# Banded attention on Trainium2: row sums taken as products with padded ones, value products in three groups, and a new order of the queues

### What does this kernel compute?

```python
# L = 1024, D = 128, H = 16, W = 128, E = D // H = 8
def _swa(xn, Wqkv, bqkv, Wp, bp):
...
    scores = jnp.einsum('bhnre,bhnse->bhnrs', qb, kc) / np.float32(np.sqrt(E))
    r = jnp.arange(W)[:, None]
    s = jnp.arange(2 * W)[None, :]
    band = (s >= r + 1) & (s <= r + W)
    first = band & (s >= W)
    mask = jnp.concatenate([first[None], jnp.broadcast_to(band, (nb - 1, W, 2 * W))], axis=0)
    scores = jnp.where(mask[None, None], scores, jnp.float32(-1e+30))
    attn = jax.nn.softmax(scores, axis=-1)
    out = jnp.einsum('bhnrs,bhnse->bhnre', attn, vc)
...
xn = _ln(x, g1, b1)
attn_out = _swa(xn, Wqkv_a, bqkv_a, Wp_a, bp_a)
ssm_out = _linattn(xn, Wqkv_s, bqkv_s, Wo_s, bo_s)
mixed = (attn_out + ssm_out) @ Wo + bo
```

### What was edited?

The row sums of the exponentials are no longer taken by ScalarE's accumulator: 16 more products per block, of `whole` with a padded column block of ones, put them into bank 7 beside the output, already in its layout. VectorE takes the reciprocal of all 128x128 of them and multiplies. The transpose and the copy of the inverse sums are gone. All copies out of bank 6 are ScalarE's. The products of a block are in three groups (`win_before`, `win_weights`, `win_own_values`), which stand between the transposes and scores of the next block; they were in one run before. The queues of TensorE, VectorE, ScalarE and GpSimd are put in a new order, the small parts of the linear attention come one block earlier, and the first hidden products, GELUs and linear products stand ahead of the last parts of the banded stage.

```diff
-        den = sb("den", [P, 2, H0])
-        rdn = sb("rdn", [P, H0])
-        rdT_w = sb("rdT_w", [P, P])
-        red = sb("red", [P, P])
+        rden_w = sb("rden_w", [P, P])
+        ones_pad = sb("ones_pad", [P, 56])
...
+            pool.memset(ones_pad[:, :], 0.0).then_inc(pool_const, 1)
+            pool.wait_ge(pool_const, 6)
+            pool.memset(ones_pad[:, 24:24 + E0], 1.0).then_inc(pool_const, 1)
...
-                for n in range(T + 1):
-                    if n < T:
-                        pad_values(n)
-                    for u in range(4 * n - 3, 4 * n + 1):
-                        if 0 <= u < 4 * T:
-                            win_mask(u)
-                        if u == 4 * (T - 1) - 3:
-                            pool.wait_ge(*den_rec(b, 1))
-                            pool.tensor_copy(lin_rd, z1[:, P:2 * P].rearrange("p (t h) -> p t h", h=H0).unsqueeze(3)
-                                             .broadcast_to([P, T, H0, E0])).then_inc(den_wide.sem, 1)
-                    if 2 <= n < T:
-                        mask_queries(n - 2)
-                    if n == 5:
+                pad_values(0)
+                for n in range(T):
+                    for u in range(4 * n, 4 * n + 3):
+                        win_mask(u)
+                    if n + 1 < T:
+                        pad_values(n + 1)
+                    win_mask(4 * n + 3)
+                    if n == 4:
                         pool.wait_ge(*scan_out(b, 1))
                         pool.tensor_tensor(z2[:, :], z0[:, :], qf[:, :], ALU.mult).then_inc(den_in.sem, 1)
+                    elif n == 6:
+                        pool.wait_ge(*den_rec(b, 1))
+                        pool.tensor_copy(lin_rd, z1[:, P:2 * P].rearrange("p (t h) -> p t h", h=H0).unsqueeze(3)
+                                         .broadcast_to([P, T, H0, E0])).then_inc(den_wide.sem, 1)
+                    if n in (1, 2, 3, 5, 6, 7):
+                        mask_queries(n - 1 - (n > 4))
...
                 def win_whole(u):
                     act.wait_ge(*win_tr(b, u + 1))
                     if u >= 6:
-                        act.wait_ge(*win_pv(b, (u - 6) // 4 + 1))
-                    act.activation(whole[u % 6].rearrange("p j r -> p (j r)"), bank(6), ACT.Copy).then_inc(win_w_a.sem, 1)
+                        act.wait_ge(*win_whole_used(b, (u - 6) // 4 + 1))
+                        act.wait_ge(*win_own(b, u - 5))
+                    act.activation(whole[u % 6].rearrange("p j r -> p (j r)"), bank(6), ACT.Copy).then_inc(win_w.sem, 1)
                 def win_exps(u):
                     act.wait_ge(*win_max(b, u + 1))
                         act.wait_ge(*win_tr(b, u - 2))
                     S = pair[u % 3][:, :, :].rearrange("p a n -> p (a n)").rearrange("p (j k) -> p j k", j=GH)
                     for j in range(GH):
-                        h = GH * (u % 4) + j
-                        ins = act.activation(pr[u % 3][:, j, :], S[:, j, P:2 * P], ACT.Exp,
-                                             bias=nmx[:, u % 4, j:j + 1], accum_out=den[:, u // 4 % 2, h:h + 1])
+                        ins = act.activation(pr[u % 3][:, j, :], S[:, j, P:2 * P], ACT.Exp, bias=nmx[:, u % 4, j:j + 1])
                     ins.then_inc(win_exp.sem, 1)
-                def win_rdenT(n):
-                    act.wait_ge(*win_rd(b, n + 1))
-                    if n:
-                        act.wait_ge(*win_out(b, n))
-                    act.activation(rdT_w[:, :], bank(6)[:, 0:P], ACT.Copy).then_inc(win_rdT.sem, 1)
-
-                for n in range(T + 1):
-                    if n:
-                        win_exps(4 * n - 1)
-                        win_whole(4 * n - 2)
-                    if n < T:
-                        win_exps(4 * n)
-                    if n:
-                        win_rdenT(n - 1)
-                    if n in (T - 1, T):
-                        act.wait_ge(*rdl_full(b, n - T + 2))
-                        act.activation(rdenT[:, (n - T + 1) * 512:(n - T + 2) * 512], bank(6), ACT.Copy)\
-                           .then_inc(rdl_out.sem, 1)
-                    if n in (2, 3):
-                        act.wait_ge(*ktok_full(b, n - 1))
-                        at = slice(4 * (n - 2), 4 * (n - 1))
-                        act.activation(ktok[:, at, :], bank(6).rearrange("p (t c) -> p t c", t=4), ACT.Copy)\
+                win_exps(0)
+                win_exps(1)
+                for n in range(T):
+                    for k in range(4):
+                        win_whole(4 * n + k)
+                        if 4 * n + 2 + k < 4 * T:
+                            win_exps(4 * n + 2 + k)
+                    if n in (1, 2):
+                        act.wait_ge(*ktok_full(b, n))
+                        act.activation(ktok[:, 4 * (n - 1):4 * n, :], bank(6).rearrange("p (t c) -> p t c", t=4), ACT.Copy)\
                            .then_inc(ktok_out.sem, 1)
-                    if n < T:
-                        win_exps(4 * n + 1)
-                        win_whole(4 * n)
-                        win_exps(4 * n + 2)
+                def lin_rden(k):
+                    act.wait_ge(*rdl_full(b, k + 1))
+                    act.activation(rdenT[:, k * 512:(k + 1) * 512], bank(6), ACT.Copy).then_inc(rdl_out.sem, 1)
+
+                lin_rden(0)
                 def lin_copy(n):
                     act.wait_ge(*lin_a(b, 4 * n + 4))
                     if n >= 2:
                         act.wait_ge(*lin_pv(b, n - 1))
...
+                hidden_gelu(0)
+                hidden_gelu(1)
                 for n in range(T):
                     lin_copy(n)
-                    for t in range(2 * n, min(2 * n + 2, T)):
-                        act.wait_ge(*fc_full(b, t + 1))
-                        act.activation(hid[:, t, :], bank(4 + t % 2), ACT.Gelu, accum_out=hst[:, 0, t:t + 1])\
-                           .then_inc(fc_gelu.sem, 1)
+                    if n == 0:
+                        lin_rden(1)
+                    if 1 <= n < 4:
+                        hidden_gelu(2 * n)
+                        hidden_gelu(2 * n + 1)
...
-                def win_whole(u):
-                    dve.wait_ge(*win_tr(b, u + 1))
-                    if u >= 6:
-                        dve.wait_ge(*win_pv(b, (u - 6) // 4 + 1))
-                    dve.tensor_copy(whole[u % 6].rearrange("p j r -> p (j r)"), bank(6)).then_inc(win_w_v.sem, 1)
-
-                def win_recip(n):
-                    dve.wait_ge(*win_exp(b, 4 * n + 4))
-                    link(dve.reciprocal(rdn[:, :], den[:, n % 2, :]))
-                    dve.tensor_copy(red[:, :].rearrange("p (h e) -> p h e", e=E0), bc(rdn[:, :], E0)).then_inc(win_rden.sem, 1)
-
                 def win_norm(n):
                     dve.wait_ge(*win_pv(b, n + 1))
-                    dve.wait_ge(*win_rdT(b, n + 1))
-                    dve.tensor_tensor(winT[:, n * P:(n + 1) * P], bank(7)[:, 0:P], rdT_w[:, :], ALU.mult)\
+                    link(dve.reciprocal(rden_w[:, :], bank(7)[:, P:2 * P]))
+                    dve.tensor_tensor(winT[:, n * P:(n + 1) * P], bank(7)[:, 0:P], rden_w[:, :], ALU.mult)\
                        .then_inc(win_out.sem, 1)
...
-                for n in range(T + 1):
-                    if n >= 1:
-                        win_whole(4 * n - 3)
-                    if n < T:
-                        win_maxima(4 * n, win_merge(4 * n))
-                    if n:
-                        win_recip(n - 1)
-                    if n < T:
-                        merged = win_merge(4 * n + 1)
-                    if n:
-                        win_whole(4 * n - 1)
-                    if n in (4, 5):
-                        kv_evac(n - 4)
-                    if n == 6:
-                        dve.wait_ge(*den_full(b, 1))
-                        dve.tensor_scalar(z1[:, 0:P], bank(6)[:, 0:P], 1e-6, None, ALU.add).then_inc(den_out.sem, 1)
-                    if n < T:
-                        win_maxima(4 * n + 1, merged)
-                        win_maxima(4 * n + 2, win_merge(4 * n + 2))
-                        win_maxima(4 * n + 3, win_merge(4 * n + 3))
-                    if n:
-                        win_norm(n - 1)
-                    if n == 4:
-                        dve.tensor_tensor_scan(z0[:, :], kf[:, :], kf[:, :], 0.0, ALU.add, ALU.bypass)\
-                           .then_inc(scan_out.sem, 1)
-                    if n == 6:
-                        dve.wait_ge(*den_out(b, 1))
-                        dve.reciprocal(z1[:, P:2 * P], z1[:, 0:P]).then_inc(den_rec.sem, 1)
+                def win_rows(u):
+                    win_maxima(u, win_merge(u))
...
+                win_rows(0)
+                win_rows(1)
+                for n in range(T + 1):
+                    for u in range(4 * n + 2, min(4 * n + 6, 4 * T)):
+                        win_rows(u)
+                    if n == T:
+                        for g in range(3):
```

(181 more changed lines are left out.)

### What did one profiled run look like?

How to read it: one execution, slowest core, us unless ns; L and a number is a source line. 1 busy time by engine, 2 the same in 40 slices (tenths; PEclk the granted TensorE clock), 3 DMA queues, 4 the chain that set the end, 5 groups by cost and what they waited for, 6 DMA issues and landing times.

```text
span 434.2 us, 7184 instructions; the slowest of 8 cores (430.5 to 434.2 us)
## 1 busy us (share of the span) xinstructions
PE 359.0 (83%) x2687; PEld 246.1 (57%) x2687; DVE 260.2 (60%) x406; ACT 235.5 (54%) x660; POOL 242.0 (56%) x183
## 2 busy tenths in 40 slices
PE   0189697777887889999948785999998999998995
PEld 0146565556666645568735454666564666665673
DVE  1625967657548547765763486556668755676333
ACT  1338376654536556579543645565667654756530
POOL 4390064665465473625958999990005994699200
PEclk9999756886567699999988996999999999999999
DMA  7500400000000000000000000000000000000000
GB/s 193 177 0 0 149 1 2 0 3 2 2 0 2 0 2 2 2 2 2 2 0 0 0 2 0 2 1 2 0 2 1 2 2 0 3 2 0 2 2 24
DMA packets 3826, 6.33 MB, mean 15 GB/s; under 512 B 528, under 2 KB 2896, under 8 KB 3536
## 3 DMA queue, kind: packets, MB, share of 16 engines
q1 hardware_dynamic: 3216, 4.67, 3.9%
q10 hardware_dynamic: 576, 1.20, 0.9%
HBM read 5.61 MB, written 0.26 MB: 14 GB/s over the span
## 4 chain that ended last, share of the span: by engine, by line
PE 66%; DVE 16%; ACT 11%; issue 3%; DMA 2%; POOL 1%; DVEq 0%; ACTq 0%; POOLq 0%
PE pair L1467 51%; PE pair L1820 7%; PE pair L1565 4%; DVE probs L1192 2%; DMA xs<-x 2%; DVE pair L1178 2%; ACT probs L933 2%; ACT tmp L872 1%; ACT big L865 1%; DVE nm L1359 1%; DVE nmx L1185 1%; DVE qsc L1089 1%; DVE qsc L1091 1%; POOL st L542 1%; DVE x L1317 1%
## 5 line engine op out<-in xcount | busy, mean ns | idle before, releaser
L1359 DVE TENSOR_REDUCE nm<-pair 128x1 f32<-128x1024 f32 (+3 forms) x64 | 49.7, 817 | 25.8 <-PE pair L1467 25.8
L790 ACT ACTIVATE probs<-pair,nmx 128x128 f32<-128x128 f32 x128 | 45.2, 383 | 17.5 <-DVE nmx L1185 17.5
L700 POOL TENSOR_SCALAR fp_w<-fp_a 128x704 f32<-128x704 f32 (+2 forms) x20 | 42.3, 2116 | 1.8
L597 POOL TENSOR_TENSOR probs<-probs,cst 128x512 f32<-128x512 f32 x17 | 21.6, 1269 | 29.4 <-ACT probs L781 24.7
L684 POOL TENSOR_TENSOR fp_a<-fp_a,qsc 128x704 f32<-128x704 f32 (+2 forms) x4 | 5.9, 1484 | 49.3 <-DVE qsc L1091 36.2
L1565 PE MATMUL pair<-cst,probs 128*128 128x128 f32 x128 | 27.5, 353 | 6.4 <-DVE probs L1192 4.3
L933 ACT ACTIVATE pb<-pair,nm 128x1024 f32<-128x1024 f32 (+3 forms) x32 | 25.1, 793 | 14.1 <-DVE nm L1359 14.1
L933 ACT ACTIVATE probs<-pair,nm 128x1024 f32<-128x1024 f32 (+3 forms) x32 | 25.1, 791 | 11.1 <-DVE nm L1359 11.0
L1467 PE MATMUL pair<-kT_hi,qT_hi 64*128 64x512 f32 (+1 forms) x96 | 21.0, 432 | 12.2 <-ACT pb L933 7.8
L790 ACT ACTIVATION_READ_ACCUMULATOR probs<-pair,nmx 128x1 f32 x128 | 28.6, 223 | 0.0
L1467 PE MATMUL pair<-KT,QT 32*128 32x256 f32 (+1 forms) x128 | 23.3, 359 | 2.9 <-ACT probs L790 2.2
(11 more groups left out here) (295 smaller groups left out, 1015.4 us busy)
## 6 DMA issues: line engine op xcount, KB each, us to landing
wts<-wtab SPq DMA_DIRECT2D x1, 1216.0 KB, 13.2
hw<-head_w SPq DMA_DIRECT2D x1, 1024.0 KB, 6.4
cst<-ctab ACTq DMA_DIRECT2D x1, 523.0 KB, 13.4
xs<-x SPq DMA_DIRECT2D x1, 512.0 KB, 8.2
wv<-wv_t SPq DMA_DIRECT2D x1, 512.0 KB, 4.6
wo<-wo_t SPq DMA_DIRECT2D x2, 256.0 KB, 5.4
wts<-wtab ACTq DMA_DIRECT2D x1, 384.0 KB, 13.5
row<-rtab ACTq DMA_DIRECT2D x1, 256.0 KB, 13.7
```

The lines of the kernel that those rows point to most:

```text
L597: pool.tensor_tensor(own_p[u % 6], whole[u % 6], cst[:, C_KLE:C_KLE + P].unsqueeze(1).broadcast_to([P, GH, P]), ALU.mult)\
L700: flink(pool.tensor_scalar((fz0 if n == 3 else fz1)[:, 0:size], fa_, op, None, ALU.is_gt))
L790: ins = act.activation(pr[u % 3][:, j, :], S[:, j, P:2 * P], ACT.Exp, bias=nmx[:, u % 4, j:j + 1], accum_out=den[:, u // 4 % 2, h:h + 1])
L1359: dve.tensor_reduce(nm1[:, i % 2, h, j:j + 1], scores_of(j, h), X, ALU.max, negate=True).then_inc(s_max, 1)
```

### What were the times without the change?

| | us |
|---|---|
| time before, median of 3 (lowest, highest) | 436.85 (435.93, 457.09) |
| profiled execution: its own time | 436.07 |
| its span, slowest core (of 430.5 to 434.2) | 434.2 |
| TensorE busy | 359.0 (83%) |
| VectorE busy | 260.2 (60%) |
| ScalarE busy | 235.5 (54%) |
| GpSimd busy | 242.0 (56%) |
| first and last of the 8 products that end a banded block (`winT`) begin at | 65.5 and 156.4 |

### What did the forecast say?

The loop over the one transpose bank, no engine being full, was taken to set the banded stage's pace; 2.5 us times 8 blocks, 20 us, and about 1 for linear products moved ahead gave 416 us, range 403 to 430.

### Faster or slower?

Run time went down by 3.2%.

The changed kernel takes 421.74 us (419.88 to 423.05, four executions) against 436.39 us before: a ratio of 0.968, 95% interval 0.962 to 0.974, or 14.7 us less by the medians.

What follows compares the result with a forecast made beforehand.

Steps and rivals of the forecast that it cites:

- Copies in VectorE's queue set the pace: Banded stage: transpose groups wait for copies out of the one transpose bank, half of them queued behind VectorE's maxima and masks.
- its second reason: Banded stage: the inverse sums add another transpose, copy and round trip through the one transpose bank in each block.
- Its third: Banded stage: a third of a block's products put between transposes hides each copy behind TensorE work.
- A block of 10.5 us: Banded block of 16 heads after the change: 14.2 us of TensorE at low clock, 7.1 at full, 9.6 at 0.74, plus waits and key products.
- The 0.74: TensorE's mean granted clock in the banded stage before, used to turn 7.1 us a block into 9.6.
- The estimate for ScalarE: Banded block: ScalarE loses 16 accumulator reads of 0.23 us each, partly overlapped, and gains two copies: 6.5 to 8 us.
- those for GpSimd (near 8) and VectorE (7 to 8): Banded block: GpSimd's masks 5.1 us, with padding and query masks near 8; VectorE loses two copies, gains a wide reciprocal.
- Eight times 2.5 us: Banded stage: 2.5 us saved in each of 8 blocks, 20 us in all.
- About 1 us for the linear products moved ahead: First linear products, moved ahead of the banded stage's last parts: about 1 us more gained.
- The price of the sum products: Banded block: the 16 added sum products cost TensorE 1.8 us at the low clock, half of the 32 value products' 3.57.
- The way to the slower side: Banded stage: gaps keep TensorE at its low clock, 15 us a block, 453 us; slower by over 2% had chance 0.06.

### Why was the prediction right, and where its steps were off?

**The main cause.** The banded stage got shorter because TensorE stops far less in it, and so more of it runs at the full clock. Before, it stood for 16.0 us in 14 waits of up to 2.2 us for copies that VectorE made, the clock fell after them to 0.50, and a block took 13.0 us on the mean; the granted clock over the stage (60 to 157 us) was 0.64 to 0.72 on the eight cores. After, those 16.0 us are gone, the clock is 0.77 to 0.91 (60 to 146 us), and a block takes 10.7 us on the slowest core and 9.4 on a typical one. Two parts of the change carry this, shown by undoing each alone: with the three groups of products in one run again the kernel took 430.1 us against 421.7 (ratio to the kernel before 0.983 against 0.968), and with the row sums by the accumulator again 428.2 (0.979). In the second, ScalarE's reads and the round trip of the inverse sums came back together, so their shares are open, and the new order of the queues was not tested by itself. Both parts act through the same clock, so their shares need not add up. That the clock has a price of its own was shown apart: 48 useless transposes put into the waits of the kernel before made it faster, 433.5 against 438.3 us.

**Forecast: faster, 416 us, 403 to 430.** Measured 421.7, ratio 0.968 (0.962 to 0.974). Direction and range were right; the gain was 14.7 us where 20.9 was forecast (436.9 less 416).

**"Copies in VectorE's queue set the pace": not what made the gain.** The prediction named the copies that stand behind maxima and masks, and with them the inverse sums' round trip through the one transpose bank. With the odd copies put back there, and all else changed, the kernel took 423.6 us, ratio 0.964 (0.957 to 0.972), no different from 0.968. The trace before put 11.7 of TensorE's 16.0 us of waiting on those copies ahead of one instruction, the transpose of the inverse sums; so the round trip, its second reason, fits better. Its third, that products between the transposes hide a copy, was right: with the products in one run, TensorE waits 5.4 us ahead of transposes for ScalarE's copies; with them spread, 1.0.

**A block of 10.5 us: right number, wrong make-up.** It was worked out as 7.1 us of TensorE at the full clock over a mean clock of 0.74, and waits. The 0.74 was read in one window of 13 us; over the whole stage that core had 0.70, and the clock after the change was 0.77 to 0.91. Measured was 10.7 us on the slowest core, so the agreement is in part luck. There is no block at a mean clock: they take 9.0 us at the full clock (80.5 to 89.5 us on core 1, TensorE busy 8.1 of them, ScalarE 7.0, GpSimd 6.7 and VectorE 6.6) and up to 15.5 us where it falls. The estimate for ScalarE (6.5 to 8 us) held; those for GpSimd (near 8) and VectorE (7 to 8) were too high. A steady mean hid that the cores would part: five of eight averaged 9.4 us a block, the other three 10.6 to 10.9, and the time is the slowest core's. The median core's gain in the profiled execution, 409.8 against 432.7 us, is 22.9 us, more than was forecast; in the other three executions the median core was at 407.7 to 414.8 us.

**Where three cores lost the clock.** VectorE's scan, a running sum over keys for the linear attention, stood ahead of its copy out of bank 6 (2.36 us of it in the chain), and TensorE waited 1.6 us for that copy. All eight cores had this wait. On five the block in which it lies took 10.9 us, and the clock stayed at 1.00 in it; on the three long ones it fell to 0.50 as the scan ended (on core 7 1.5 us later), and the block took 15.5, 15.5 and 13.9 us. Two blocks later these three needed 14.5 us where the others needed 11.5, and one of them had already had a first block of 15.0 us. Why the same wait took the clock from three cores and not from five isn't known. With the scan moved two blocks ahead the wait was 0.2 us and the kernel took 408.2 to 415.4 us. The scan was in the trace before, with a wait of 2.2 us behind it, and the prediction gave it no term: of what was measured, this miss cost most. The Trainium skill, "TensorE: Matmul & The Clock Gate", in its part on the clock gate, says that the throttled state is the default and that activity releases the throttle, and it has two states, half rate and full rate. The trace agrees on the two states: the windows show 0.50, 1.00 and mixtures of them.

**Eight times 2.5 us: mis-sized.** It is seven intervals, and the first block ends later, at 71.4 us where it was 65.5 (69.5 on a typical core), which fits its products now standing between the transposes of the next block, though no run tested that. The seven intervals give 90.9 - 74.6 = 16.3 us, less 5.9 us for the later start, which is 10.4 us, not 20.

**About 1 us for the linear products moved ahead: too small.** From the last banded block to the last linear one it is 27.3 us on all cores, where it was 30.8 to 31.0: 3.5 us. No run undid this part alone.

**The price of the sum products, 1.8 us a block at the low clock: right size, larger weight.** The group took 1.94 us at the low clock and 1.08 at the full one, and with 12 of the 16 left out the kernel took 412.2 us, 9.6 us less. That is more than the 6.4 us that 0.8 us a block make at the full clock. A block at the full clock was 0.6 us shorter, 8.4 instead of 9.0, and the rest came with a higher clock, 0.85 against 0.77 on the slowest core.

**The way to the slower side** was a TensorE held at 0.50, 15 us a block. Such blocks exist, but only two or three on each long core (15.5 and 14.5 us on core 1); the rest of the stage was even enough.

### What carries over to other kernels?

Where TensorE's clock moves between two levels, read a stage by its single blocks and by every core, not by means: the same wait may cost its own length on one core and a slow block on another, and the slowest core sets the time. Put independent TensorE work between an evacuation and the next user of its bank, also at the price of more work in all; and look through the other engines' queues for long instructions that stand ahead of an evacuation (here a scan), since moving one such instruction gave another 6 to 14 us on top of the 14.7 us of the whole change. A wait in the trace names an engine, not a remedy: which instruction waited, and what it could have stood behind, told more than whose copy it was.

### What did the runs show of the hardware that was not expected?

- A wait of 1.6 us, with the partly idle stretch ahead of it, took the clock from 1.00 to 0.50 on three cores and left it on five others of the same execution, though core 1, which lost it, and core 5, which kept it, both had TensorE busy 8.69 us of the same 11. With 12 of the 16 sum products left out, the same wait took it from all eight. The five lost it too, for some 3 us, about 20 us later, where no wait was longer than 0.7 us (core 5 at about 113 us). Once down, it stayed down while TensorE was busy 2.00 of 2.00 us in several windows running (core 1, 94 to 104 us).
- More work can be faster: 48 transposes that serve nothing, put into the waits of the kernel before, made it 4.9 us shorter, and its clock from 60 to 140 us rose from 0.68 to 0.73 on core 5.
- VectorE's scan holds up what GpSimd does beside it. GpSimd's copy of the padded values (128x128) took 2.28 us beside the scan (core 1), and took 0.29 us in the other blocks. With the scan moved two blocks ahead, that copy took 0.29 us too (core 2), and the operation that now stood beside the scan, the difference of the padded values, took 2.45 us where it takes 0.46 otherwise. So moving the scan also took 2.0 us out of GpSimd's queue at that place; how much of the gain is due to this was not taken apart from TensorE's wait.
